# Four-byte zeroing and a three-way split of the selection matrices, constants as separate steps, and more identity products ahead of the first transposes

## The diff under test

- `lay` is zeroed in words of four bytes on both engines. VectorE zeroes the third that belongs to part 1 and copies its six pieces itself; GpSimd zeroes the other two thirds, and ScalarE copies their eight pieces. Before, ScalarE copied all fourteen, after both zeroings.
- The constants of the first two buffers of `va` come after VectorE's pieces of `lay`, those of the other two after the statistics of the first batches; the copy of v waits only for its own buffer's.
- GpSimd's constants `minus` and `pick` are steps of their own in the table: `minus` after `rstd1` of batch 0, `pick` after `part3` of batch 0. Before, both stood after `part3` of batch 0.
- Ahead of the first transposes stand 24 identity products where 12 stood; some other counts of `FILL` move by one or two.
- The identity products of batches 14 and 15 write into `bank_a` and wait for the last copy of the maxima, where they wrote into `pvp` and waited for the last copy of the attention's result.
- Most numbers of `TIMES` shift; of TensorE's 535 steps four change places with a neighbour or nearly so, and on the other engines about two dozen steps move by a few places.

```diff
 FILL = {
-    "maxT": {0: 9, 1: 1}, "qk": {0: 2, 2: 1}, "s1_2": {1: 3, 2: 1}, "s1_4": {1: 3},
-    "s1_5": {0: 1, 3: 1}, "v": {1: 1, 2: 1}, "xT": {0: 12, 3: 5},
+    "maxT": {0: 10, 1: 1}, "qk": {0: 2, 1: 2, 2: 1}, "s1_2": {1: 2, 2: 1},
+    "s1_4": {0: 2, 1: 3}, "s1_5": {3: 1}, "v": {1: 1},
+    "xT": {0: 24, 3: 5, 4: 1},
...
                 if b in FILL_LAST.get(name, {}):
-                    pe.wait_ge(pv_copied, NB)
+                    pe.wait_ge(max_copied, NB)
                     for _ in range(FILL_LAST[name][b]):
-                        pe.matmul(pvp[:, 0, 0:P], ident[:], ident[:], start=True, stop=True)
+                        pe.matmul(bank_a[:, 0:P], ident[:], ident[:], start=True, stop=True)
...
                         if n == 0:
-                            pe.wait_ge(lay_done, 14)
+                            pe.wait_ge(lay_done0, 6)
+                            pe.wait_ge(lay_done, 8)
...
             act.wait_ge(identb_done, 1)
-            act.wait_ge(lay_zeroed, 2)
-            for n in range(3):
-                for q in range(2):
-                    for slots in (SLOTS_OF_Q, SLOTS_OF_K)[q][n]:
-                        for u in range(2):
-                            src = ident_bf[:].rearrange("p (d u x a) -> p u x a d", d=DH, u=2, a=1)[:, u]
-                            rows = lay[:, n, q, :, 64 * u:64 * u + ROWS].rearrange("p x (a d) -> p x a d", d=DH)
-                            nc.scalar.copy(rows[:, :, slots], src.broadcast_to([P, X, len(range(STACKS)[slots]), DH])).then_inc(lay_done, 1)
+            act.wait_ge(lay_zeroed, 1)
+            for n in (1, 2):
+                for src, dst in lay_steps(n):
+                    nc.scalar.copy(dst, src).then_inc(lay_done, 1)
...
-                    if b == 0:
-                        act.wait_ge(va_consts, 3 * RING)
+                    if b < RING:
+                        act.wait_ge(va_consts, 3 * (b + 1))
...
-            nc.vector.memset(lay[:, 0].rearrange("p q x r -> p (q x r)"), 0.0).then_inc(lay_zeroed, 1)
+            nc.vector.memset(lay_words[:, 0:X * WIDTH], 0.0).then_inc(lay_zeroed0, 1)
+            dve.wait_ge(identb_done, 1)
+            dve.wait_ge(lay_zeroed0, 1)
+            for src, dst in lay_steps(0):
+                nc.vector.tensor_copy(dst, src).then_inc(lay_done0, 1)
             for r in range(2):
-                va_constants(r)
                 nc.vector.memset(rw[r][:, TT * E:], 0.0).then_inc(rw_zeroed, 1)
...
+                if due(tick, "va0") is not None:
+                    for r in range(2):
+                        va_constants(r)
...
-            nc.gpsimd.memset(lay[:, 1:3].rearrange("p n q x r -> p (n q x r)"), 0.0).then_inc(lay_zeroed, 1)
+            nc.gpsimd.memset(lay_words[:, X * WIDTH:3 * X * WIDTH], 0.0).then_inc(lay_zeroed, 1)
...
-                if due(tick, "part3") == 0:
-                    nc.gpsimd.memset(minus[:], -1.0).then_inc(minus_done, 1)
+                if due(tick, "pickm") is not None:
                     nc.gpsimd.memset(pick[:], 0.0).then_inc(pick_zeroed, 1)
...
+                if due(tick, "minusm") is not None:
+                    nc.gpsimd.memset(minus[:], -1.0).then_inc(minus_done, 1)
```

More of the change, by code:

```diff
@@ L35 @@
 TIMES = {
-    "load_x": [0, 25, 72, 98, 345, 520, 656, 1130, 1948, 1973, 2634, 2857, 3824, 4995, 5908, 7908],
-    "va0": [0],
-    "load_wqkv": [50],
[5 rows of a table removed]
-    "wqk": [276],
-    "apply1": [298, 473, 609, 680, 928, 1458, 2476, 2569, 3453, 4745, 5722, 6574, 8517, 8983, 9793, 10765],
-    "xT": [348, 658, 892, 1126, 1565, 2547, 3380, 4422, 5142, 6539, 7491, 8463, 9303, 10247, 11433, 12140],
-    "xT_copy": [370, 719, 914, 1148, 1587, 2634, 3401, 4540, 5276, 6560, 7513, 8503, 9371, 10378, 11472, 12194],
[8 rows of a table removed]
@@ L56 @@
[L56 to L61, removed]
[3 rows of a table removed]
-    "spill": [None, 975, 1617, 2183, 2702, 3115, 4080, 5437, 6480, 7181, 7954, 9382, 9995, 10920, 11976, 12864],
-    "qh_copy": [990],
[6 rows of a table removed]
-    "stack": [None, 1211, 1853, 2539, 3020, 3849, 5020, 5813, 6716, 7813, 8495, 9702, 10706, 11165, 12642, 13128],
-    "load_wgu": [1224],
[4 rows of a table removed]
@@ L79 @@
-    "load_minus": [1306],
[3 rows of a table removed]
[L83 to L89, removed]
@@ L90 @@
-    "load_wd": [1626],
[9 rows of a table removed]
-    "load_wout": [1998],
[7 rows of a table removed]
-    "load_bias": [2158],
[8 rows of a table removed]
-    "pv_copy": [2431, 3415, 4158, 4822, 5761, 6911, 7589, 8896, 9650, 10466, 11485, 12468, 13598, 14373, 15214,
-        16213],
-    "osel": [2472, None, None, None, None, None, None, None, None, None, None, None, None, None, None, 16255],
-    "recip": [2691, 3701, 4588, 5503, 6249, 7342, 8162, 9296, 10092, 11031, 11887, 12801, 13954, 14985, 15497,
-        16321],
-    "norml": [2780, None, None, None, None, None, None, None, None, None, None, None, None, None, None, 16410],
@@ L123 @@
-    "proj": [2805, 4048, 4826, 5768, 6619, 7640, 8494, 9528, 10382, 11444, 12275, 13197, 14274, 15246, 15870,
-        16493],
-    "proj_copy": [2876, 4086, 4863, 5805, 6697, 7678, 8556, 9598, 10490, 11523, 12414, 13309, 14312, 15286,
-        15908, 16531],
-    "stats2": [2916, 4181, 4983, 5864, 6750, 7701, 8580, 9619, 10537, 11566, 12452, 13331, 14385, 15306, 15953,
-        16555],
-    "aggr2": [2947, 4290, 5011, 5916, 6886, 7813, 8681, 9740, 10659, 11594, 12559, 13418, 14463, 15334, 15991,
-        16583],
@@ L131 @@
-    "rstd2": [3039, 4305, 5026, 5932, 6902, 7828, 8696, 9755, 10794, 11622, 12575, 13434, 14478, 15383, 16071,
-        16612],
-    "apply2": [3107, 4373, 5093, 6152, 7011, 7898, 8764, 10017, 11149, 11768, 12642, 13739, 14548, 15468,
-        16138, 16714],
-    "add2": [3154, 4421, 5261, 6311, 7059, 8114, 8876, 10221, 11197, 11816, 12901, 13840, 14595, 15571, 16185,
-        16762],
-    "stats3": [3194, 4476, 5328, 6370, 7239, 8261, 8960, 10297, 11246, 12200, 12981, 13879, 14740, 15620,
-        16225, 16805],
@@ L139 @@
-    "aggr3": [3222, 4579, 5383, 6473, 7333, 8299, 9184, 10344, 11343, 12293, 13140, 13907, 14869, 15659, 16253,
-        16843],
-    "rstd3": [3237, 4594, 5434, 6488, 7368, 8332, 9233, 10359, 11366, 12308, 13155, 13923, 14955, 15684, 16298,
-        16858],
-    "apply3": [3305, 4681, 5583, 6613, 7526, 8607, 9385, 10427, 11433, 12375, 13222, 14207, 15050, 15752,
-        16366, 16926],
-    "x3T": [3368, 4787, 5672, 6662, 7629, 8717, 9517, 10532, 11488, 12433, 13302, 14263, 15143, 15805, 16425,
-        16976],
@@ L147 @@
-    "x3T_copy": [3439, 4808, 5709, 6684, 7663, 8738, 9560, 10553, 11510, 12455, 13324, 14285, 15166, 15827,
-        16446, 16998],
-    "pv_spill": [None, 3447, 4235, 4854, 5793, 6943, 7621, 8927, 9682, 10497, 11517, 12500, 13629, 14404, 15245],
-    "router": [3469, 4854, 5796, 6720, 7695, 8759, 9632, 10574, 11545, 12521, 13489, 14317, 15223, 15847,
-        16470, 17021],
-    "lg": [3508, 4893, 5830, 6773, 7729, 8810, 9680, 10625, 11603, 12555, 13551, 14351, 15257, 15883, 16504, 17055],
-    "gu0": [3535, 4919, 5856, 6889, 7749, 8851, 9789, 10792, 11744, 12576, 13612, 14489, 15289, 15898, 16521,
-        17069],
@@ L155 @@
-    "den_load": [None, 3561, 4425, 4965, 5983, 7151, 7783, 9039, 9844, 10676, 11629, 12612, 13766, 14826, 15357],
-    "tanh0": [3589, 4973, 5940, 6943, 7803, 8969, 9843, 10910, 11807, 12681, 13670, 14587, 15353, 15953, 16576,
-        17123],
-    "pv_load": [None, 3591, 4395, 5382, 5953, 7336, 7732, 9069, 9874, 10646, 11719, 12737, 13796, 14516, 15649],
[15 rows of a table removed]
-    "norm": [None, 3964, 4678, 5593, 6433, 7547, 8295, 9400, 10259, 11121, 12011, 13030, 14044, 15199, 15799],
-    "tanh2": [3971, 5356, 6269, 7125, 8154, 9156, 10081, 11135, 12051, 12922, 13874, 14766, 15555, 16107,
-        16700, 17247],
@@ L177 @@
-    "hb1": [3986, 5359, 6234, 7295, 8146, 9114, 10021, 11140, 12045, 12966, 13853, 14782, 15464, 16082, 16687,
-        17234],
-    "ha2": [4001, 5415, 6333, 7271, 8245, 9193, 10175, 11157, 12073, 13009, 13916, 14853, 15580, 16129, 16722,
-        17269],
-    "g_recip": [4073, 5202, 6349, 7040, 8141, 8983, 9994, 10698, 11866, 13004, 14037, 14701, 15458, 16009,
-        16702, 17250],
-    "top": [4078, 5091, 6093, 6895, 7822, 8853, 9778, 10668, 11993, 12622, 13763, 14472, 15412, 15923, 16635,
-        17182],
@@ L185 @@
-    "weights": [4114, 5213, 6385, 7096, 8153, 9186, 10005, 10709, 12048, 13068, 14157, 14724, 15485, 16023,
-        16714, 17315],
-    "hb2": [4165, 5488, 6355, 7318, 8284, 9215, 10197, 11231, 12095, 13031, 13938, 14878, 15605, 16151, 16772,
-        17291],
-    "gu3": [4191, 5439, 6279, 7319, 8229, 9239, 10091, 11169, 12077, 13011, 13882, 14855, 15530, 16109, 16713,
-        17261],
-    "tanh3": [4245, 5493, 6345, 7389, 8283, 9357, 10145, 11250, 12131, 13065, 13999, 14910, 15584, 16177,
-        16767, 17315],
@@ L193 @@
-    "wT": [4281, 5350, 6448, 7287, 8308, 9288, 10213, 11007, 12175, 13267, 14294, 14773, 15596, 16073, 16763],
```

(179 more changed lines are left out.)

## What the kernel has to compute

```python
def reference(...):
    x = x + _layernorm(attn(_layernorm(x), w_qkv, w_out))
    x = x + _layernorm(ffn(_layernorm(x), Wr, Wg, Wu, Wd, Sg, Su, Sd, expert_bias))
    return x
# attn: qkv = x @ w_qkv; softmax(q k^T / sqrt(128)) @ v per head; @ w_out
# ffn:  logits = x @ Wr + bias; top 2 of 8, softmax of the two; silu(x@Wg)*(x@Wu) @ Wd per expert;
#       plus silu(x @ Sg) * (x @ Su) @ Sd
```

## The kernel as it stood

| | |
|---|---|
| time, median of 3 runs | 382.46 us (381.01 to 385.31) |
| the profiled execution: its time / its span | 384.87 us / 383.1 us |
| PE busy | 360.0 us, 94% of the span |
| DVE busy | 308.3 us, 80% |
| ACT busy | 269.4 us, 70% |
| POOL busy | 202.4 us, 53% |
| the chain that ended last | PE 62%, POOL 9%, issue 8%, DMA 7%, SyncE's queue 4%, ACT 4%, DVE 4% |
| mean granted clock of TensorE | 0.974 |
| granted clock, 1.5 to 5.8 us / 9.9 to 13.0 us / 21.6 to 24.5 us | 1.00 / 0.50 / 0.50 |
| PE's longest waits | 4.1 us for the first transposes' input, 2.8 us for the DMA of the row maxima of batch 0, 2.6 us for the copies of xT |

### Profiler output for the unedited kernel

How to read it: one execution, slowest core, us unless ns; L and a number is a source line. 1 busy time by engine, 2 the same in 40 slices (tenths; PEclk the granted TensorE clock), 3 DMA queues, 4 the chain that set the end, 5 groups by cost and what they waited for, 6 DMA issues and landing times.

```text
span 383.1 us, 10046 instructions
## 1 busy us (share of the span) xinstructions
PE 360.0 (94%) x3312; PEld 232.2 (61%) x3312; DVE 308.3 (80%) x782; ACT 269.4 (70%) x517; POOL 202.4 (53%) x518
## 2 busy tenths in 40 slices
PE   4979699999999999999999999999999999999992
PEld 4957455655456556566656656575756466577872
DVE  7158558898998999799999889999998986757471
ACT  6363256868887986878788887786877876974422
POOL 7440302444357273848383754754845656858644
PEclk9789879999999999999999999999999999999998
DMA  2119963864536745649434947545683033222201
GB/s 75 40 29 183 171 117 108 193 177 110 145 99 124 199 96 142 171 121 238 111 92 116 230 133 185 111 110 163 142 186 104 17 100 86 64 81 82 66 8 43
DMA packets 59922, 45.65 MB, mean 119 GB/s; under 512 B 8966, under 2 KB 56966, under 8 KB 59870
## 3 DMA queue, kind: packets, MB, share of 16 engines
q1 hardware_dynamic: 56638, 44.02, 45.5%
q10 hardware_dynamic: 3232, 0.99, 2.2%
HBM read 26.69 MB, written 17.81 MB: 116 GB/s over the span
## 4 chain that ended last, share of the span: by engine, by line
PE 62%; POOL 9%; issue 8%; DMA 7%; SPq 4%; ACT 4%; DVE 4%; POOLq 0%; ACTq 0%; DVEq 0%
PE pvp L657 13%; PE sc L626 8%; PE bank_d L806 8%; PE sc L641 8%; PE bank_d L822 6%; PE bank_d L807 5%; PE bank_d L664 4%; PE bank_a L709 4%; DMA ks<-qk_dram 3%; DVE mx L1020 2%; POOL hidden L1225 2%; POOL rstd L1159 2%; DMA qs<-mT 2%; PE bank_a L718 1%; DMA pv_dram<-pv_sb 1%
## 5 line engine op out<-in xcount | busy, mean ns | idle before, releaser
L1020 DVE TENSOR_REDUCE mx<-sc 128x4 f32<-128x1024 f32 x128 | 154.0, 1220 | 23.7 <-PE sc L626 22.5
L875 ACT ACTIVATE pr<-sc 128x1024 f32<-128x1024 f32 x128 | 129.9, 1024 | 33.0 <-PE sc L641 32.5
L657 PE MATMUL pvp<-pr,va 128*32 128x256 f32 x1024 | 68.7, 386 | 0.0
L806 PE MATMUL bank_d<-x3T,wg_sb 128*128 128x256 f32 x160 | 54.6, 423 | 1.6 <-DVE hidden L1115 1.5
L641 PE MATMUL sc<-qs,ks 51*128 51x256 bf16 x512 | 49.2, 276 | 4.4 <-DMA qs<-mT 2.8
L626 PE MATMUL sc<-ks,qs 48*128 48x256 bf16 x512 | 49.1, 275 | 1.1 <-DMA ks<-qk_dram 0.5
L1225 POOL TENSOR_TENSOR hidden<-hidden,rwb 128x256 f32<-128x256 f32 x60 | 43.1, 731 | 9.2 <-DMA rwb<-rw_dram 8.8
L807 PE MATMUL bank_d<-x3T,wu_sb 128*128 128x256 f32 x160 | 47.6, 379 | 0.0
L1159 POOL TENSOR_TENSOR rstd<-vareps,mhalf 128x2 f32<-128x2 f32 x64 | 44.6, 696 | 0.7 <-ACT xn L835 0.7
L1154 POOL TENSOR_TENSOR vareps<-mv,eps 128x2 f32<-128x2 f32 x64 | 12.7, 198 | 60.7 <-DVE mv L1012 60.6
L958 ACT ACTIVATE th<-bank_d 128x256 f32<-128x256 f32 x80 | 30.7, 384 | 18.5 <-PE bank_d L807 16.2
(11 more groups left out here) (112 smaller groups left out, 513.8 us busy)
## 6 DMA issues: line engine op xcount, KB each, us to landing
rwb<-rw_dram SPq DMA_DIRECT2D x30, 256.0 KB, 4.3
qk_dram<-parts SPq DMA_DIRECT2D x30, 192.0 KB, 3.2
qs<-qk_dram SPq DMA_DIRECT2D x30, 192.0 KB, 4.6
ks<-qk_dram SPq DMA_DIRECT2D x30, 192.0 KB, 5.1
qk_dram<-parts SPq DMA_DIRECT2D x30, 128.0 KB, 2.8
pv_dram<-pv_sb SPq DMA_DIRECT2D x14, 256.0 KB, 2.3
x_sb<-in_L_attn_x_dram SPq DMA_DIRECT2D x16, 128.0 KB, 2.7
out_dram<-x SPq DMA_DIRECT2D x16, 128.0 KB, 1.8
```

The costliest lines, as they stand in the source:

```text
L657: mm = pe.matmul(pvp[32 * j:32 * j + 32, g, :], values[:, X * c + 4 * g + j, 32 * tt:32 * tt + 32], pr[:, k, c * N:(c + 1) * N], start=(tt ...
L806: pe.matmul(bank_d[bank][:, 0:N], wg_sb[:, ORDER[n], :], x3T[b % 2][:], start=True, stop=True)
L875: nc.scalar.activation(pr[:, 2 * s:2 * s + 2, :].rearrange("p k n -> p (k n)"), sc[PAIR["s2", b, s]][:].rearrange("p u c n -> p (u c n)"), ...
L1020: nc.vector.tensor_reduce(mx[b % 2][:, :, :, s].rearrange("p c u -> p u c"), sc[PAIR["s1", b, s]][:], AX.X, ALU.max).then_inc(max_done, 1)
```

## Expected

TensorE, busy over 90% from about 50 us, left only the start to gain: 1.4 + 1.3 + 2 + 1 = 5.7 us by the first scores, less some 0.7, gives 5.0 us and 377.5 us, range 374 to 381.

## On the chip

Faster: a run takes 1.2% less time than it did.

The new kernel takes 377.89 us (median of 5 runs, 376.88 to 380.47); the kernel before took 382.46 us. The ratio is 0.9884 with a 95% interval of 0.9845 to 0.9923: 1.2% faster, 4.6 us. The profiled execution spans 378.7 us, against 383.1 us.

A forecast was written before the change was run, and what follows sets the result against it.

The forecast's parts named there:

- The start decides, and what is gained there is kept: Whole kernel: TensorE is over 90% busy from about 50 us, so only gains before its first scores pay, lasting to the end.
- First transposes: Kernel start: shorter zeroing and ScalarE copies let TensorE's transposes start near 8.5 us instead of 9.9, 1.4 us gained.
- Clock behind the first transposes: From 9.9 to 13.0 us: twelve more products keep the clock at 1.00, not 0.50, speeding the q and k product; 1.3 us.
- GpSimd's memset: Near 20.3 us: moving it from ahead of batch 3's scale gives back about 2 us, plus about 1 us of low clock.
- What is given back: Some 0.7 us off the 5.7 us sum, for added products, VectorE's chain of maxima and the row-maxima DMA.
- The rival: At the start, slow 24 products delay the transposes; with later gaps from reordering, 384 us; slower by over 1%: 0.06.

## Looking back

### Why the prediction was right, and which of its terms was mis-sized

The change made the kernel 4.6 us faster (377.9 us against 382.5, ratio 0.9884, interval 0.9845 to 0.9923); a second measurement of it gave the ratio 0.9881. Foretold were 377.5 us.

The main cause, shown by experiments: the twelve added identity products, and GpSimd's memset of 1.79 us moved to an earlier place. These two alone, put into the kernel before, bring the first products of the attention scores (the first scores below) from 25.76 us to 21.64 us, where the whole change brings them to 21.23, and give the ratio 0.9916 (0.9880 to 0.9952), 3.2 of the 4.4 us that the ratios show. The memset alone gives 22.78 us and 0.9941 (0.9910 to 0.9973), the products alone 23.35 us and 0.9962 (0.9935 to 0.9988). No run tells apart what the other reordered steps give.

**The start decides, and what is gained there is kept: held for the whole change, less well for its parts.** 4.53 us at the first scores stand beside 4.6 us in the time. For the two parts together it is 4.12 us at the first scores and 3.2 us in the time, for the memset alone 2.98 and 2.3, for the products alone 2.41 and 1.5. All these leads are counted from one trace of the kernel before, of an execution 2.4 us above the median, so they are more likely too large than too small.

On the way the lead moved. ScalarE issues the loads of the feed-forward weights with the conversion of batch 3 behind them, and these issues took until 33.8 us (two of the rows of ScalarE in the new kernel's timeline, the queue and the engine):

```profile
31.86 1.89 ACTq L864 DMA_DIRECT2D wu_sb<-in_L_ffn_Wu_dram  x1
33.85 0.59 ACT L913 CAST parts<-bank_a 128x512 bf16<-128x512 f32 x1 [5.46 <-issue]
```

So the copy of the row maxima started only 2.9 us earlier than before (35.6 against 38.5 us). The products behind its DMA started 4.0 us earlier (41.6 against 45.6), and the low clock about there (granted 0.50) lasted 3.4 us (42.0 to 45.4) instead of 6.8 (45.3 to 52.2). That made the lead 5.3 us at the first copy of the attention's result (57.3 against 62.5 us); it was 4.3 us at the last (340.7 against 345.0). This low stretch is luck in part: with 12 products, with GpSimd's constants put back and with the memset alone moved, the traces have none at all between 36 and 48 us, and that first copy starts at 55.7, 56.3 and 56.5 us, ahead of the whole change's 57.3, though their first scores were 0.4 to 1.7 us behind it.

**First transposes, 1.4 us: mis-sized, 0.4 us came.** ScalarE's and GpSimd's sides were priced well (1.59 us for the zeroing where 1.5 was foretold, 2.24 us for eight copies where 2.3 was). The step that failed is that ScalarE, free near 5.7 us, would wait for a scale ready near 7.7 us as before: the scale itself came 0.83 us later (ready at 8.50 us, 7.67 before), since VectorE's own share was left without a price. Its six copies take 2.37 us, the constants of `va` another 1.6 us behind them, and the statistics slip from 5.09 to 5.93 us. With those constants behind the statistics, the statistics start at 4.28 us and the transposes at 8.85 us. With the matrices made as before and the rest of the change kept, the transposes start at 9.93 us: the split is worth 0.4 us there. Its worth at the end stays open: the ratio without it is 0.9925 (0.9887 to 0.9963), 1.6 us above the whole change, with intervals that overlap.

**Clock behind the first transposes, 1.3 us: held, 1.2 us.** The first q and k product takes 1.10 us instead of 1.95, and between the transposes and the first conversion 1.2 us are saved (1.57 less 0.38). With 12 products again the clock fell to 0.50 from about 11 us on. The other traces say the same: up to 13 us the clock is 1.00 in all seven with 24 products, and falls to 0.50 in all three with 12.

**GpSimd's memset, 2 us and 1 us of clock: held in the sum, wrong in its parts.** From the first conversion to the first scores the lead grew by 3.0 us (1.57 to 4.53). Of the wait for the scale 1.7 us came: with GpSimd's constants put back and the rest of the change kept, the first scores were 1.73 us later. The second stretch at the low clock (0.50 from 21.6 to 24.5 us before), which the prediction gave to the memset as well, stayed away in that run: TensorE waited 2.41 us and the next product still ran at 1.00, in 1.10 us. In the traces the two parts overlap, 2.98 and 2.41 us singly and 4.12 us together. Whether the added products remove that stretch too, or it comes and goes with the execution, is open, since it stands only in the one trace of the kernel before.

**What is given back, 0.7 us, so 5.0 us in all:** the lead was smaller at the first scores (4.5 for 5.7 foretold) and in the times nothing of it is missing, so two errors of about a microsecond cancel. That 377.5 us was met to 0.4 us is luck to that extent. The rival, that the 24 products run slowly and hold the transposes back, was near: foretold to end near 8.4 us, they ended between 8.5 and 9.5 us over the traces (7.02 to 8.01 us long), with the normalized rows ready at about 9.5 us. With the rows ready earlier, as with VectorE's constants moved, the products are what the transposes wait for.

### What to carry to other kernels

When work moves off an engine, price it on the engine that receives it and look at what stands behind it there: here six copies that left ScalarE pushed back the statistics that ScalarE then waited for. A constant that nobody needs soon should not stand ahead of a scale that ScalarE, and TensorE behind it, wait for: moving 1.79 us of work on an engine busy 53% of the time brought the first scores 3 us forward in the trace, and 1.7 us with the rest of the change in place. Idle products before a pipeline's start kept the clock high for the next products in every trace, but they must end before the real input is ready. Where two measures may remove the same low-clock stretch, run them together before adding them up. And a lead read from two single traces is not yet a gain in time: for the parts of this change the times showed 60 to 80% of it.

### What the runs showed of the hardware

- GpSimd's memset goes by elements: 3584 of two bytes took 3.08 us, the same bytes as 1792 of four took 1.59 us, and 2048 two-byte elements in only 4 partitions took 1.79 us. VectorE's took 0.81 us in both kernels: in the trace of before it stands as 896 uint32 although the program asked for 1792 bf16. The Trainium skill, "VectorE: DVE Perf Modes", section "Zero memsets can be issued as uint32 (trn2)", says that a VectorE memset takes one cycle per element whatever its type and that a zero memset of narrow elements can be issued as words. The trace agrees on the second; on the first no run here shows a VectorE memset of narrow elements to compare with. Only GpSimd's had something to gain.
- The length of a wait does not tell whether TensorE's clock falls behind it. It was 0.50 behind a wait of 2.39 us in the kernel before and from 42.0 us on behind one of 1.98 us in the new kernel, and 1.00 behind 2.85 us with the 24 products alone and behind 2.41 us with the constants put back.
- Where the low stretch between 36 and 46 us lies belongs to the execution: two traces of the same program had it at 42 and at 37 us, and spans of 378.7 and 377.0 us. Three traces of programs with parts of the change had none there. A difference of 1.5 us between two single traces of this kernel is not an effect.
